# Expert 0's gating rows copied on chip into the front half's token tiles, in an encoder, attention and two-level mixture-of-experts kernel

**Trace summary.** How to read it: one execution, slowest core, us unless ns; L and a number is a source line. 1 busy time by engine, 2 the same in 40 slices (tenths; PEclk the granted TensorE clock), 3 DMA queues, 4 the chain that set the end, 5 groups by cost and what they waited for, 6 DMA issues and landing times. The chain is left out here.

```text
span 1533.2 us, 27185 instructions
## 1 busy us (share of the span) xinstructions
PE 1328.6 (87%) x9592; PEld 1094.6 (71%) x9592; DVE 911.0 (59%) x1848; ACT 723.5 (47%) x1520; POOL 476.8 (31%) x383
## 2 busy tenths in 40 slices
PE   4389999999879994789999999999999999999744
PEld 2266666666657772678888888888888888887633
DVE  7627667776775653565755656557556566472234
ACT  5366555665425552364554454645545545453100
POOL 3604334433442222134233242332332423322100
PEclk9999999999999996899999999999999999999977
DMA  2000000000002335142262542623625336326787
GB/s 39 0 1 22 22 12 22 22 22 18 16 28 112 125 122 169 42 118 83 80 188 77 145 125 75 189 82 84 187 75 156 114 82 176 95 81 211 233 278 257
DMA packets 168295, 152.72 MB, mean 100 GB/s; under 512 B 26449, under 2 KB 162738, under 8 KB 168210
## 3 DMA queue, kind: packets, MB, share of 16 engines
q1 hardware_dynamic: 163858, 145.30, 32.3%
q10 hardware_dynamic: 4352, 6.29, 1.1%
HBM read 97.03 MB, written 41.94 MB: 91 GB/s over the span
## 5 line engine op out<-in xcount | busy, mean ns | idle before, releaser
L1897 POOL TENSOR_TENSOR x_w1l<-x_w1r,x_w1h 128x1024 fp32r<-128x1024 f32 x64 | 152.7, 2385 | 246.2 <-ACT x_w1h L1772 246.2
L1843 ACT ACTIVATE x_gl<-pair,x_b1T 128x512 f32<-128x512 f32 x128 | 88.0, 688 | 235.4 <-PE pair L1518 235.2
L1696 DVE SCALAR_TENSOR_TENSOR x_av<-pair,x_b1T,x_gl 128x512 f32<-128x512 f32 x128 | 96.0, 750 | 153.9 <-ACT x_gl L1843 153.3
L1534 PE MATMUL pair<-x_w2r,x_av 128*128 128x192 f32 x1024 | 177.9, 327 | 6.9 <-DVE x_av L1696 6.3
L1534 PEld LDWEIGHTS pair<-x_w2r,x_av 128*128 128x128 f32 x1024 | 166.7, 190 | 9.6 <-DVE x_av L1696 8.0
L1514 PE MATMUL pair<-x_sAh,x_w1h 128*128 128x512 f32 x256 | 111.6, 436 | 9.7 <-POOL x_w1l L1897 7.3
L817 DVE RECIPROCAL a_rden<-a_den 96x512 f32<-96x512 f32 x32 | 107.0, 3344 | 2.7 <-ACT a_den L960 2.7
L1515 PE MATMUL pair<-x_sAl,x_w1h 128*128 128x512 f32 x256 | 101.2, 395 | 0.0
L1516 PE MATMUL pair<-x_sAh,x_w1l 128*128 128x512 f32 x256 | 101.2, 395 | 0.0
L1517 PE MATMUL pair<-x_sB,x_w1h 128*128 128x512 f32 x256 | 101.1, 395 | 0.0
L1518 PE MATMUL pair<-x_sB,x_w1l 128*128 128x512 f32 x256 | 100.7, 394 | 0.0
(11 more groups left out here) (225 smaller groups left out, 3156.2 us busy)
## 6 DMA issues: line engine op xcount, KB each, us to landing
x_w1r<-in_L_ffn_w SPq DMA_DIRECT2D x64, 256.0 KB, 3.2
x_w1r<-in_L_ffn_w SPq DMA_DIRECT2D x128, 128.0 KB, 3.1
yn_d<-a_qp SPq DMA_DIRECT2D x16, 768.0 KB, 3.3
x_w2r<-in_L_ffn_w SPq DMA_DIRECT2D x32, 384.0 KB, 3.3
x_oS<-x_os SPq DMA_DIRECT2D x128, 96.0 KB, 2.2
c_o2b<-o_d SPq DMA_DIRECT2D x16, 768.0 KB, 10.0
arena<-yn_d SPq DMA_DIRECT2D x14, 768.0 KB, 6.6
h_d<-a_h SPq DMA_DIRECT2D x16, 384.0 KB, 2.4
```

The lines of the kernel that those rows point to most:

```text
L1534: ins = mm(out, av[:, (NHC * e + h) % (NHC + 2), cols], w2r[e % 2][:, h, :], start=h == 0, stop=h == NHC - 1)
L1696: v.scalar_tensor_tensor(av[:, n % (NHC + 2), :], bank[n % 2][:, :], b1T[:, c:c + 1], gl[n % 2][:, :], ALU.add, ALU.mult).then_inc(u_act, 1)
L1843: f_(gl[n % 2][:, :], bank[2 + n % 2][:, :], ACT.Gelu_apprx_tanh, bias=b1T[:, c:c + 1]).then_inc(u_gl, 1)
L1897: p.tensor_tensor(w1l[j % 2][:, :, :, :].rearrange("p a c n -> p (a c n)"), w1r[j % 2][:, :, :, :].rearrange("p a c n -> p (a c n)"), w1h[ ...
```

**Timings so far.**

- time, median of 3 runs: 1539.42 us (1534.35 to 1539.65)
- the profiled execution: time, span: 1535.27 us, 1533.2 us
- TensorE matmul busy: 1328.6 us (87%)
- ScalarE / VectorE / GpSimd busy: 723.5 (47%) / 911.0 (59%) / 476.8 us (31%)
- stores of `yn` to DRAM: 16, issued from 460.5 to 594.8 us, 9.2 us apart; median 3.3 us to landing
- TensorE in 465 to 595, 595 to 601, 601 to 615 us: busy 120.88, 0.00 and 4.26 us; granted clock 0.97, 0.50 and 0.50
- DMA in 465 to 595, 595 to 601, 601 to 615 us: share 0.30, 0.52 and 1.05; 114, 178 and 262 GB/s

**Computes.**

```python
h = tok_encoding(x)                                  # (32, 256, 192)
h = h + attn(_layernorm(h))                          # random-feature attention
h = h + ffn(_layernorm(h))                           # the part below

# ffn: b, G, g, d = 32 x 256 tokens as 128 groups of 64; E1, S1, E2 = 8, 16, 4
logits1 = jnp.einsum('bGgd,esd->bGges', xg, phi)
disp1 = jax.nn.softmax(logits1, axis=2)
slots = jnp.einsum('bGgd,bGges->bGesd', xg, disp1)
yn = _l2norm(slots) * scale * gamma2[None, None, :, None, :]
means = yn.reshape(b, G, E1, m, ns, d).mean(axis=4)
se2 = jnp.einsum('bGkmd,kdf->bGkmf', means, w_slot2)
se2 = _l2norm(se2.reshape(...)) * scale
logits2 = jnp.einsum('bGksd,bGkemd->bGksem', yn, se2)
slots2 = jnp.einsum('bGksd,bGksem->bGkemd', yn, disp2)
u = jnp.einsum('bGkemd,kedh->bGkemh', slots2, w1) + b1
act = v * gelu(gate)                                 # v, gate = split(u)
o = jnp.einsum('bGkemh,kehd->bGkemd', act, w2) + b2
# ... o is combined twice, back to the tokens
```

**Modification.** Each gating step i issues, behind its store of `yn` to DRAM, two more transfers from the same tile: the 16 partitions of expert 0 go to 128 partitions (16 slots x 8 groups) of token tile i of the first `yk`, 192 columns and then 64 columns. These tiles are the start of `arena`, which is now allocated at the beginning and holds during attend `eT` (in the same place as `yk`), `et`, `z`, weights, `kp` and `va`. The copy of step 0 waits until the attention's matmuls have read `eT` for the last time. To make room, `lc`, `ld`, `cT` and `dT` lie behind `yn` in the tiles `qp`. The end of attend no longer waits for the `yn` transfers. Experts does not load `yk` for expert 0: its first tiles wait for the counts of the first 14 steps, the last pair for all 16, and the load for expert 1 waits for all stores. The list of SyncE's transfers for expert 0 now begins with `ws`.

```diff
--- before.py
+++ after.py
@@ -99,24 +99,23 @@
         ident = cst[:, C_ID:C_ID + P]
         pair = [ctx.enter_context(nc.psum_tensor(f"pair{i}", [P, 1024], F32)) for i in range(4)]
         bank = [pair[i // 2][:, 512 * (i % 2):512 * (i % 2) + 512] for i in range(8)]
+        arena = sb("arena", [P, ARENA])
+        eT = arena[:, 0:NB * P].rearrange("p (b n) -> p b n", b=NB)
+        et = arena[:, NB * P:NB * (P + R * 64)].rearrange("p (b r u) -> p b r u", b=NB, r=R)
+        z = arena[:, NB * (P + R * 64):NB * (P + R * 64 + R * U)].rearrange("p (b r u) -> p b r u", b=NB, r=R)
+        rest = arena[:, NB * (P + R * 64 + R * U):ARENA]
+        wv, gam, bet, gin, g2r = (rest[:, D * i:D * (i + 1)] for i in range(5))
+        wqk = rest[:, 5 * D:5 * D + 2 * NC_ * P].rearrange("p (c g n) -> p c g n", c=NC_, g=2)
+        spare = rest[:, 5 * D + 2 * NC_ * P:]
+        yn_stored = [sem(f"yn_stored{i}") for i in range(2)]
         with ExitStack() as cw:
-            wqk = sb("wqk", [P, NC_, 2, P], c=cw)
-            wv = sb("wv", [P, D], c=cw)
             rfs = sb("rfs", [P, 2, M], c=cw)
             wp = [sb("wp0", [F, D], c=cw), sb("wp1", [F + 1, D], c=cw)]
             phiT = sb("phiT", [F, 2, P], c=cw)
-            gam = sb("gam", [P, D], c=cw)
-            bet = sb("bet", [P, D], c=cw)
-            gin = sb("gin", [P, D], c=cw)
-            g2r = sb("g2r", [P, D], c=cw)
-            z = sb("z", [P, NB, R, U], c=cw)
-            et = sb("et", [P, NB, R, 64], c=cw)
-            eT = sb("eT", [P, NB, P], c=cw)
             with ExitStack() as c0:
                 encode(nc, c0, lambda n: sem("enc_" + n), lambda n, s, dt=F32: sb("e_" + n, s, dt, c0), bank, locals())
             with ExitStack() as c1:
                 attend(nc, c1, lambda n: sem("at_" + n), lambda n, s, dt=F32: sb("a_" + n, s, dt, c1), bank, locals())
-        arena = sb("arena", [P, ARENA])
         late = sem("late")
         with ExitStack() as c2:
             experts(nc, c2, lambda n: sem("ex_" + n), lambda n, s, dt=F32: sb("x_" + n, s, dt, c2), bank, locals())
@@ -481,9 +480,9 @@
     XW = D + 1
 
     fs = [sb(f"fs{c}", [P, R, 2, 256]) for c in range(NC_)]
-    kp = sb("kp", [P, 4, H, M])
+    kp = g["spare"][:, 0:4 * H * M].rearrange("p (t h m) -> p t h m", t=4, h=H)
     qp = [sb(f"qp{i}", [P, NC_, 2, R, 2, P]) for i in two]
-    va = sb("va", [P, R, 2, 4, 64])
+    va = g["spare"][:, 4 * H * M:4 * H * M + R * 512].rearrange("p (r b t d) -> p r b t d", r=R, b=2, t=4)
     kvT = sb("kvT", [P, 2, KT])
     kvo = sb("kvo", [P, 2, NC_, 2, 2, 32])
     den = sb("den", [F, 2, 2 * S])
@@ -502,16 +501,18 @@
     f2 = sb("f2", [P, 2 * R])
     xc = sb("xc", [P, 2, R, D])
     xn = sb("xn", [P, NB, R, XW])
-    lc = sb("lc", [P, 4, P])
-    ld = sb("ld", [P, 4, P])
+    qf = [t[:, :, :, :, :, :].rearrange("p c g r b n -> p (c g r b n)") for t in qp]
+    QY = 2 * GQ * D
+    lc, ld = (t[:, QY + 4 * P:QY + 8 * P].rearrange("p (t n) -> p t n", t=4) for t in qf)
     mx = sb("mx", [P, 4])
     md = sb("md", [P, 2, GQ])
-    cT = [sb(f"cT{i}", [P, 2, S]) for i in two]
-    dT = [sb(f"dT{i}", [P, 4, P]) for i in two]
+    cT = [t[:, QY + 8 * P:QY + 12 * P].rearrange("p (b s) -> p b s", b=2) for t in qf]
+    dT = [t[:, QY:QY + 4 * P].rearrange("p (t n) -> p t n", t=4) for t in qf]
     ssq = sb("ssq", [P, 2, GQ])
     sr = sb("sr", [P, 2, GQ])
     sqj = kp[:, :, :, :].rearrange("p t h m -> p (t h m)")[:, 0:2 * GQ * XW].rearrange("p (b q d) -> p b q d", b=2, q=GQ)
     xnT = [fs[i][0:F, :, :, :].rearrange("p r a n -> p (r a n)") for i in two]
+    first = eT[:, :, :].rearrange("p (t u) n -> p t (u n)", u=2)
     yn = [qp[i][:, :, :, :, :, :].rearrange("p c g r b n -> p (c g r b n)")[:, 0:2 * GQ * D] for i in two]
 
     s_init = sem("at_init")
@@ -527,7 +528,7 @@
     cT_mm, dT_mm, c_exp, d_exp = sem("cT_mm"), sem("dT_mm"), sem("c_exp"), sem("d_exp")
     sl_half = sem("sl_half")
     sl_mm, sl_sq, sl_r, sl_y = sem("sl_mm"), sem("sl_sq"), sem("sl_r"), sem("sl_y")
-    s_cT, s_yn = [sem(f"combT_stored{i}") for i in two], [sem(f"yn_stored{i}") for i in two]
+    s_cT, s_yn = [sem(f"combT_stored{i}") for i in two], g["yn_stored"]
     block = ctx.enter_context(nc.Block())
     INIT = 5
 
@@ -556,6 +557,12 @@
             sp.dma_start(g["combT_d"].rearrange("(n b) p s -> n p b s", b=2)[i], cT[i % 2][:, :, :]).then_inc(s_cT[i % 2], 16)
             sp.wait_ge(sl_y, 2 * i + 2)
             sp.dma_start(g["yn_d"].rearrange("t e s b q d -> t (e s) (b q d)")[i], yn[i % 2]).then_inc(s_yn[i % 2], 16)
+            if i == 0:
+                sp.wait_ge(v_mm, NI)
+                sp.wait_ge(qk_mm, NC_ * NI)
+            rows = yn[i % 2][0:NS, :].rearrange("s (x d) -> s x d", d=D)
+            sp.dma_start(first[:, i, 0:D], rows[:, :, :]).then_inc(s_yn[i % 2], 16)
+            sp.dma_start(first[:, i, D:2 * P], rows[:, :, P:D]).then_inc(s_yn[i % 2], 16)
 
         for n in range(NI):
             store_h2(n)
@@ -564,7 +571,6 @@
         for u in two:
             sp.wait_ge(s_h2[u], 16 * NI // 2)
             sp.wait_ge(s_cT[u], 16 * NI // 2)
-            sp.wait_ge(s_yn[u], 16 * NI // 2)
 
     @block.tensor
     def _(pe):
@@ -888,7 +894,7 @@
         def yn_(i, b):
             dve.wait_ge(sl_r, 2 * i + b + 1)
             if b == 0 and i >= 2:
-                dve.wait_ge(s_yn[i % 2], 16 * (i // 2))
+                dve.wait_ge(s_yn[i % 2], 48 * (i // 2))
             for q in range(GQ):
                 ins = v.scalar_tensor_tensor(yn[i % 2][:, (GQ * b + q) * D:(GQ * b + q + 1) * D],
                                              slots(b, q)[:, 0:D], sr[:, b, q:q + 1], g2r[:, :],
@@ -1235,7 +1241,6 @@
     h2c, cTc = late_views(g["arena"])
     assert at[0] == ARENA
     S2_BANKS = (2, 5, 6, 3)
-    FIRST_TILES = 4
 
     def slots_bank(k, i):
         return i % 2 if k is None else 5 + i % 2
@@ -1266,18 +1271,21 @@
             if exists(2 * NQ * (f - 1) + 2 * NQ - 1):
                 sp.wait_ge(s2_mm, 1)
                 sp.wait_ge(s2_mm, 2 * NQ * (f - 1) + 2 * NQ)
-            src = g["yn_d"].rearrange("t e s b q d -> e (s b q) t d")[f]
-            half = FIRST_TILES if isinstance(f, int) and f == 0 else TE // 2
-            for h, tiles in enumerate((slice(0, half), slice(half, TE))):
-                sp.dma_start(yk[:, tiles, 0:D], src[:, tiles, :]).then_inc(s_yk[h], 16)
-                sp.dma_start(yk[:, tiles, D:D + DB], src[:, tiles, P:D]).then_inc(s_yk[h], 16)
-                if h == 0:
-                    if exists(f - 1):
-                        sp.wait_ge(ws_lo, 1)
-                        sp.wait_ge(ws_lo, f)
-                    sp.dma_start(ws[:, 0, :], g["w_slot2"][f, 0:P, :]).then_inc(s_ws, 16)
-                    for r in two:
-                        sp.dma_start(ws[r * DB:(r + 1) * DB, 1, :], g["w_slot2"][f, P:D, :]).then_inc(s_ws, 16)
+            if isinstance(f, int) and f == 1:
+                for u in two:
+                    sp.wait_ge(g["yn_stored"][u], 48 * NB // 4)
+            if not (isinstance(f, int) and f == 0):
+                src = g["yn_d"].rearrange("t e s b q d -> e (s b q) t d")[f]
+                for h in two:
+                    tiles = slice(h * TE // 2, (h + 1) * TE // 2)
+                    sp.dma_start(yk[:, tiles, 0:D], src[:, tiles, :]).then_inc(s_yk[h], 16)
+                    sp.dma_start(yk[:, tiles, D:D + DB], src[:, tiles, P:D]).then_inc(s_yk[h], 16)
+            if exists(f - 1):
+                sp.wait_ge(ws_lo, 1)
+                sp.wait_ge(ws_lo, f)
+            sp.dma_start(ws[:, 0, :], g["w_slot2"][f, 0:P, :]).then_inc(s_ws, 16)
+            for r in two:
+                sp.dma_start(ws[r * DB:(r + 1) * DB, 1, :], g["w_slot2"][f, P:D, :]).then_inc(s_ws, 16)
             if isinstance(f, int) and f == 0:
                 sp.wait_ge(s_zero, 1)
             if exists(f - 1):
@@ -1382,13 +1390,20 @@
         def turn_slots(f, k, i):
 
             if i == 0:
-                pe.wait_ge(s_yk[0], 32 * f + 32)
+                if k is None:
+                    for u in two:
+                        pe.wait_ge(g["yn_stored"][u], 48 * (NB // 4 - 1))
+                else:
+                    pe.wait_ge(s_yk[0], 32 * f)
                 if exists(8 * (f - 2) + 7):
                     pe.wait_ge(x_ev, 8 * (f - 2) + 8)
                 if exists(f - 1):
                     pe.wait_ge(b1_ev, f)
-            if i == (FIRST_TILES // 2 if k is None else 4):
-                pe.wait_ge(s_yk[1], 32 * f + 32)
+            if i == 4 and k is not None:
+                pe.wait_ge(s_yk[1], 32 * f)
+            if i == 7 and k is None:
+                for u in two:
+                    pe.wait_ge(g["yn_stored"][u], 48 * (NB // 4))
             if i < 2:
                 if exists(2 * NQ * (f - 1) + 2 * NQ - 1):
                     pe.wait_ge(s2_lo, 2 * NQ * (f - 1) + 2 * NQ)
```

**Predicted.** The hand-over from attend to experts was taken as bounded by w_slot2's landing and split; starting the inner slots near 608 us, not 614.68, gains 6.7 us, kept to the end: 1532.3 us, between 1526.5 and 1537.5.

**Effect.** The edit cost 0.59% of the run time.

| | before | changed |
|---|---|---|
| time, median | 1539.42 us (1531.89 to 1540.34) | 1548.57 us (1544.58 to 1550.78) |
| the profiled execution's span | 1533.2 us | 1548.0 us |
| TensorE matmul busy | 1328.6 us | 1337.0 us |

The changed kernel takes 1.0059 times the time of the kernel before, 95% interval 1.0041 to 1.0078: it is slower by 0.59%, clear of the noise, with an interval that reaches down to 0.41%.

What follows compares the result with a forecast made beforehand.

Steps and rivals of the forecast that it cites:

- hand-over: Between attend's last store of yn (594.76 us) and the first inner slots (614.68): only a hand-over runs, to be shortened 6.7 us.
- From there the order of the work is the same, so the gain is kept to the end.: From the first inner slots of experts on: work order unchanged, so the 6.7 us gained stays to the end.
- The gain at the hand-over, sized 6.7 us: From attend to experts: the first inner slots start near 608 us, against 614.68, 6.7 us earlier.
- w_slot2 at 7.9 us behind the last store: Start of experts: w_slot2, alone on the queue, lands by 601.8 to 602.5 us, about 5 us earlier.
- its split: Start of experts, ScalarE, GpSimd, ScalarE: splitting w_slot2 takes 1.48 + 3.42 + 0.84 us with small gaps.
- SyncE's two extra issues: End of attend: SyncE spends some 1.2 us more on two issues.
- it enters experts: End of attend: SyncE enters experts near 596.4 us instead of 598.5.
- That the split of w_slot2 and not the token load caps the gain: Start of experts: w_slot2's landing and split, a second chain ending almost level with the token tiles, caps removing the token load.
- The copies during gating cost nothing.: Gating steps: the added copies are free; a step lasts 9.2 us, DMA used to 0.30, yn rewritten two steps later.
- The strongest way to a slower kernel: Gating: extra transfers or issues cost half a microsecond in each of 16 steps, w_slot2 no earlier, 1547 us; slower 0.06.

**Why the prediction was wrong.**

**The main cause.** The change rewrote the shared load routine so that w_slot2 is issued behind both halves of the token tiles, and it did so for experts 1 to 7 too, where no token load was taken away. In these seven interleaved experts w_slot2 then lands too late for ScalarE, which waited 20.4 us for it in sum (660 to 1400 us) against 0.3 us before. With this order put back and everything else of the change kept, the kernel took 1533.66 us, 0.9965 times the kernel before; with the order alone changed in the kernel before, it took 1552.65 us, 1.0082 times. Together these two runs account for the slowdown: 0.9965 times 1.0082 is 1.0047, within the interval of the measured 1.0059 (1.0041 to 1.0078). The hand-over gives about 0.0035 and the order costs 0.008 to 0.009.

**How a late load became lost time.** The traces show two ways, both through the order of work on an engine. The first is ScalarE's: its split of w_slot2 stands ahead of GELUs and of copies of turned tokens. In the first interleaved expert TensorE stood still for 5.1 us until such a copy was made, nearly all of the 5.3 us that this expert lost; over the experts it waited 10.1 us for these copies, and not at all before. The second goes on through GpSimd: landing, high part of w_slot2 on ScalarE (1.5 us), low part on GpSimd (3.5 us), then on GpSimd the low part of a w1 block (2.4 us), and TensorE's fifth up step, the fifth of 16 pieces of an expert's first matmul, starting 0.13 us behind that. In a later expert, the one whose tokens are first loaded at 1182.6 us, this step came 2.4 us later than before, counted from the first token load: 1.6 us because ScalarE made the high part of the w1 block later, and 0.8 us because of GpSimd's queue. Taking the split of w_slot2 one GELU later won nothing (1547.98 us), as both ways were still there. Taking the w1 block first on both engines brought 1539.51 us with w_slot2 issued as late, a little over half of the loss back. It eases both ways at once, so how the loss divides between them stays open. The Trainium skill (PSUM — Partial Sum Buffer, Engine vs sequencer instructions) says that the queues of ScalarE, VectorE and GpSimd are strict FIFO. The trace agrees: in the changed kernel the w1 split starts on GpSimd at 1201.56 us, when the w_slot2 split ends, although its input was ready at 1200.6.

**"From there the order of the work is the same, so the gain is kept to the end."** This is the step that failed: the order of the loads was not the same, and everything behind the hand-over lost 17 us in the traces, where the prediction put nothing. The diff shows it: before, w_slot2 was issued inside the loop over the halves, behind the first; after, it stands behind the loop. I read that for expert 0, where the loop is empty, and never asked what the same lines do for the others. Between the two traces six experts lost 0.3 to 5.3 us each and the rest of the kernel 4.3 us, together nearly three times the one-time gain of 6.1 us; by the medians the order costs 14.5 us (1.0059 against 0.9965) and the hand-over gives 5.4.

**The gain at the hand-over, sized 6.7 us.** Right: counted from the last store of yn, the first inner slots start 13.8 us behind it, against 19.9 us before, 6.1 us won. The terms were near too: w_slot2 at 7.9 us behind the last store against 7.0 to 7.7 forecast, its split 5.9 us. Two were a little small: SyncE's two extra issues take 0.56 + 1.25 us and not 1.2, and it enters experts 2.9 us behind the store and not 1.6. That the split of w_slot2 and not the token load caps the gain was right as well.

**The forecast of 1532.3 us, 1526.5 to 1537.5.** The kernel with the old order of loads took 1533.66 us. So the forecast described that kernel, not this one. The sum of 6.7 us would give 1532.7 us; the 0.4 us more has no term.

**"The copies during gating cost nothing."** Right: the stores of yn stay 9.2 us apart with them, at a DMA share of 0.45 against 0.30. Only the last two steps are shorter, 7.0 and 7.4 us before and 8.0 and 7.4 us in the changed kernel; the 8.0 is there as well with the order of loads alone changed and no copies. The strongest way to a slower kernel that the prediction named, these copies holding up the gating, did not happen; the true one was not among the rivals.

**Moving the tiles.** With the tiles alone moved the kernel took 1540.72 us, ratio 1.0007 (0.9992 to 1.0022): no cost.

**What to carry to other kernels.**

When a diff takes one use away from a routine that a loop calls for all other items, list the order of its transfers for the other items too: a small delay there is paid once for each. A weight that an engine splits or converts early in its queue has a latest landing time; look in the steady state whether the engine waits for it (here 0.3 us in one expert of seven before the change, and in all seven once it was issued 4 to 5 us later), and put that load ahead of those that are needed later. And when an engine waits for a late transfer, what costs may be ready work that queues behind the dependent step, on that engine and on the next one, so look on each for the first operation whose own inputs were there early.

**What the runs showed of the hardware.**

The time at which gating begins differs by some 3 us between two executions with the same instructions up to there, and goes with TensorE's granted clock around 430 to 450 us. The windows of the kernel before (us; busy time of the engines, granted clock, DMA share, GB/s):

```profile
430.00:440.00 10.00, 6.96 (x35) 6.12 (x35) 7.59 (x23) 1.02 (x1) 2.19 (x2) 0.70 0.01 2
440.00:450.00 10.00, 8.59 (x55) 5.66 (x54) 6.89 (x21) 2.21 (x3) 6.80 (x6) 1.00 0.18 66
```

and of the kernel with the order of loads alone changed, whose attend block is the same:

```profile
430.00:440.00 10.00, 6.85 (x26) 6.24 (x27) 7.59 (x23) 1.02 (x1) 2.11 (x2) 0.55 0.01 2
440.00:450.00 10.00, 9.41 (x46) 6.51 (x45) 4.60 (x15) 2.02 (x3) 6.80 (x6) 0.77 0.18 66
```

TensorE is partly idle as the attention runs out (7.0 us busy of 10), the granted clock falls toward its lower level (0.5 of full, 1.2 of 2.4 GHz), and it comes back earlier or later. The first store of yn is at 460.5 us in the one and 463.3 in the other, the last at 594.8 and 598.7. Of these 3.9 us, 2.9 are there at the first store and 1.0 comes in the last step but one. The profiled executions of all eight kernels, one of each, fit this: the granted clock in the two windows was 0.83 and 1.00 where the first store was at 460.2 us, 0.70 and 1.00 where it was at 460.5, 0.59 to 0.66 and 0.83 to 0.90 where it was at 462.0 to 462.3, and 0.55 or 0.56 and 0.76 or 0.77 where it was at 463.3 to 463.4. That the clock is the cause is read from these pairs alone; no run changed it by itself. The kernel with the copies, the moved tiles and the split behind that of w1 had its last store at 594.5 us. So the 3.9 us that the changed kernel's profile shows there are not the change's work: one profiled execution of each kernel can be 3.9 us, a quarter of a per cent, off another before the change acts at all, and the seven executions of the kernel before span 8.5 us, over half a per cent. Only stretches counted from a common event compare well.
